# 34 more columns of the list by source placed by TensorE, 34 fewer scattered by GpSimd, in a graph and expert network

**Trace summary.** One profiled execution on the slowest core, in us unless ns is written; L12 is line 12 of the kernel. 1 busy time (PEld: TensorE's weight loads), 2 busy tenths in 40 slices (PEclk: granted clock), 3 DMA queues, 4 the chain that ended last, 5 costly groups with the idle time before them and its releaser, 6 DMA issues. The chain is left out here.

```text
span 6561.1 us, 95168 instructions
## 1 busy us (share of the span) xinstructions
PE 5051.6 (77%) x22209; PEld 3790.9 (58%) x22209; DVE 3822.5 (58%) x14518; ACT 2745.4 (42%) x8472; POOL 3840.1 (59%) x3897
## 2 busy tenths in 40 slices
PE   2368883997788429993888688857689997899798
PEld 0146662665566317772666466646456665899576
DVE  8557775234666561114888588861467745899422
ACT  0025654222444302222887488831311134899311
POOL 3777775775777657605777477746667720677000
PEclk9777885999878559996999799968889988555699
DMA  3013340101433325543444444431144420001000
GB/s 113 10 44 106 106 103 19 11 11 31 155 105 106 63 72 170 179 164 94 106 105 105 75 105 106 106 46 56 47 122 131 132 57 6 8 8 8 17 13 20
DMA packets 328600, 498.57 MB, mean 76 GB/s; under 512 B 111182, under 2 KB 232840, under 8 KB 328152
## 3 DMA queue, kind: packets, MB, share of 16 engines
q0 software_dynamic: 162112, 325.26, 20.7%
q1 hardware_dynamic: 157256, 153.67, 7.5%
q10 hardware_dynamic: 8784, 14.76, 0.6%
HBM read 421.78 MB, written 71.61 MB: 75 GB/s over the span
## 5 line engine op out<-in xcount | busy, mean ns | idle before, releaser
L985 PE MATMUL e_psO<-e_ROWS,e_S 128*128 128x257 f32 (+3 forms) x4080 | 1266.2, 438 | 4.7 <-DVE e_ROWS L1067 4.0
L890 POOL DMA_INDIRECT e_ROWS<-table,dst_other x880 | 845.4, 961 | 277.2 <-issue 230.6
L890 POOL DMA_INDIRECT e_ROWS<-table,src_other x840 | 816.8, 972 | 276.0 <-issue 235.4
L985 PEld LDWEIGHTS e_psO<-e_ROWS,e_S 128*128 128x128 f32 x4080 | 828.5, 236 | 77.1 <-DVE e_ROWS L1067 7.1
L942 ACT ACTIVATE e_VAL<-e_S,e_FAR 128x128 f32<-128x128 f32 x2160 | 696.2, 390 | 237.6 <-DVE e_FAR L1144 221.8
L1016 PE MATMUL e_psS<-ident,e_S 128*128 128x128 f32 x2040 | 510.2, 339 | 186.7 <-DVE e_S L1156 181.6
L900 ACT ACTIVATE e_ST<-e_psS 128x256 f32<-128x256 f32 x1020 | 388.1, 380 | 388.1 <-PE e_psS L1016 385.6
L1719 DVE SCALAR_TENSOR_TENSOR X<-m_psB,gates,X 128x256 f32 x275 | 133.1, 484 | 685.3 <-PE m_psB L1680 670.9
L1016 PEld LDWEIGHTS e_psS<-ident,e_S 128*128 128x128 f32 x2040 | 280.1, 168 | 424.6 <-DVE e_S L1156 377.7
L1000 PEld LDWEIGHTS e_psZ<-e_NB,e_ST 128*128 128x128 f32 x2400 | 392.1, 233 | 206.4 <-issue 202.1
L177 POOL DMA_INDIRECT dst_table<-dst_rec,dst_row x391 | 389.4, 996 | 176.6 <-issue 118.0
(11 more groups left out here) (526 smaller groups left out, 10542.7 us busy)
## 6 DMA issues: line engine op xcount, KB each, us to landing
m_W<-in_mW SPq DMA_DIRECT2D x64, 1024.0 KB, 5.4
e_ROWS<-table,src_other POOLq DMA_INDIRECT x1260, 2.8
e_ROWS<-table,dst_other POOLq DMA_INDIRECT x880, 2.8
src_table<-os_fill ACTq DMA_DIRECT2D x20, 672.0 KB
e_FE<-src_table SPq DMA_DIRECT2D x210, 64.0 KB
m_XR<-rows SPq DMA_DIRECT2D x32, 256.0 KB
results<-m_Y SPq DMA_DIRECT2D x32, 256.0 KB, 2.2
rows<-e_zeros SPq DMA_DIRECT2D x12, 640.0 KB
```

Of the source, the lines that this page charges most:

```text
L890: pool.indirect_dma_start(out=ROWS[:, v, i, :], out_offset=None, in_=table, in_offset=bass.IndirectOffsetOnAxis(ap=other[:, c:c + 1], axis ...
L985: ins = pe.matmul(psO[:, v % 2, i % each, 0:tw], S[:, v, i, :], ROWS[:, v, i, :], start=(shared or i == 0), stop=(shared or i == G - 1))
```

**Timings so far.**

| | us |
|---|---|
| time, median of 3 (6556.58 to 6562.43) | 6561.86 |
| the profiled execution's own time | 6562.92 |
| its span in the trace | 6561.1 |
| granted TensorE clock, mean | 0.833 |
| busy over the span: PE, PEld, DVE, ACT, POOL | 5051.6, 3790.9, 3822.5, 2745.4, 3840.1 |
| "od": POOL's first instruction | 98.89 |
| "od": POOL's first scatter | 99.81 |
| "od": the first test of the ranking, DVE | 138.91 |
| "od": the last predicated copy of the ranking starts | 221.30 |
| "t0": first scatter | 283.29 |
| "t0": last scatter | 428.46 |
| "e0": first matmul | 441.62 |
| the 238 scatters of both stages: busy, idle before them | 252.2, 77.6 |
| one column's two writes by DVE, from one `pick` to the next | 0.60 |
| one matmul of a column (each column is two), in a run of 11 | 0.39 |

**Reference program.**

```python
x = x + _L0_gnn_ref(_layernorm(x), edge_index, ...)    # sums over src of e[edge] * h[dst[edge]]
x = x + _L0_ffn_ref(...)
x = x + _L1_gnn_ref(_layernorm(x), edge_index, ...)    # again over src
x = x + _L1_ffn_ref(...)
x = x + _L2_gnn_ref(...)                               # over dst
...
hp = jax.ops.segment_sum(e[:, None] * h[dst], src, num_segments=n_nodes)
```

**Change tried.** The columns of the list by source are divided anew. Columns are dealt in four runs: by TensorE in "od", by TensorE in "t0", by GpSimd in "od", by GpSimd in "t0".

| columns | before | after |
|---|---|---|
| TensorE in "od" | 75 | 100 |
| TensorE in "t0" | 78 | 87 |
| GpSimd in "od" | 124 | 106 |
| GpSimd in "t0" | 114 | 98 |

In "od" each of the 25 ranking steps of VectorE is followed by three columns, not two.

```diff
-IN_TABLE = 78
-IN_LIST = 124
+IN_TABLE = 87
+IN_LIST = 106
...
             for b in range(NT):
                 place(b, b % 2)
                 if spread:
-                    spread.dve(dve, 2)
+                    spread.dve(dve, 3)
...
             if spread:
-                spread.pe(pe, 2 * NT)
+                spread.pe(pe, 3 * NT)
...
-                cuts = [0, 3 * NT, 3 * NT + IN_TABLE, 3 * NT + IN_TABLE + IN_LIST, m]
+                cuts = [0, 4 * NT, 4 * NT + IN_TABLE, 4 * NT + IN_TABLE + IN_LIST, m]
```

**After the run.** Faster: a run takes 0.77% less time than it did.

| | before | after |
|---|---|---|
| time, median of 4 runs, us | 6559.22 | 6508.77 |
| ratio of times, 95% interval | | 0.9923 (0.9909 to 0.9936) |
| span of the profiled execution, us | 6561.1 | 6501.7 |
| ranking stage "od": one step of the ranking, us | 3.36 | 3.93 |
| "od": end of the last scatter, us | 277.90 | 237.83 |

The change makes the kernel 0.77% faster, about 50 us. By the two traces the ranking stage gives 282.75 - 249.45 = 33.3 us and the table stage 147.97 - 127.76 = 20.2 us. One of the four executions after was a slow one, 8848.08 us at a granted clock of 0.611 where the other three had 0.839 to 0.842 (6503.6 to 6511.28 us); the ratio leaves it out.

A forecast was written before the change was run, and what follows sets the result against it. The prediction took GpSimd's scatters to bound the ranking and table stages: 6561.9 us less 20 us (table) and 8 us (ranking) gave 6534 us, 8 times in 10 between 6515 and 6545.

The forecast's parts named there:

- The direction: Whole kernel: faster by over 0.2% at chance 0.91, within 0.2% at 0.06, slower at 0.03.
- In both GpSimd's scatters end last.: Ranking and table stage: GpSimd's scatters finish last, with VectorE idle 52.03 us and 33.76 us.
- Table stage, 16 scatters fewer, 20 us, VectorE's slack shrinking to some 5 us.: Table stage: 16 scatters fewer at 1.26 us save 20 us; VectorE's slack of 33.76 us covers its added columns.
- Two scatters go with each step of 3.36 us.: Ranking: GpSimd is locked to the 25 steps, its two scatters a step taking 1.69 and 1.07 us.
- The third scatter at 1.7 us, so its end still meets the scan: again two scatters a step.: Ranking, step of 3.96 us: next scan starts 2.2 us behind the copy's end, so 50 scatters remain in the steps.
- Of 22.7 us 15 are given back: 8 us saved: Ranking: 18 scatters fewer give 22.7 us; 25 steps longer by 0.60 us cost 15 us, leaving 8 us.
- at most 14 us more: Ranking: up to 14 us more saved if the third scatter slips through in part of the steps.
- Nothing behind the two stages is changed.: After the ranking and table stages: nothing is changed, so no saving or cost was counted there.
- The prediction's way to a slower kernel, a lower granted clock: Later TensorE-bound stages, some 4000 us: clock 0.01 below 0.833 costs about 48 us, giving 6582 us; slower had chance 0.03.

**Why the kernel got faster by more than was predicted.**

The prediction was 6534 us, 28 us faster, with a range down to 6515 us; measured were about 50 us. The direction and the table stage were right. The ranking stage was wrong, and most of the gain lies there.

The main cause of the measured outcome, in numbers: the third pair of writes makes a ranking step of VectorE 3.93 instead of 3.36 us. The third scatter then starts ahead of the next scan and no longer 0.11 us behind its start, and three scatters of GpSimd pass in each step instead of two. GpSimd's loss to VectorE over the ranking stage falls from 21.5 to 4.5 us, 17 us, which come on top of the 22.7 us of 18 scatters fewer. This was shown from both sides. With all columns dealt as in the kernel before and only an unread third pair written in each step, pure added work, the kernel became 17.8 us faster (ratio 0.9975, 0.9966 to 0.9985) and the stage 15.8 us shorter. With the changed deal and the third pair moved out of the step, two scatters a step came back and the stage was 19.1 us longer than in the changed kernel. With one unread `pick`, half a pair, more in each step (3.50 us in most steps, 0.14 us more than before) the stage was already 12.0 us shorter, in one profiled execution.

Point by point:

- *"In both GpSimd's scatters end last."* Of the ranking and the table stage, and right before the change. After it this holds in the table stage (VectorE waits 7.46 us for the read-back). In the ranking stage VectorE ends at 244.55 us and GpSimd's last scatter at 237.83 us, yet the next stage starts at 249.45 us. Which of the two sets that is not quite settled. GpSimd's gap of 12.15 us is the same, 12.14 us, in the kernel with the third pair moved out of the step. There VectorE had been done for 23.47 us, and from the end of the last scatter at 256.91 us to 268.38 us no engine shows an instruction. This speaks for GpSimd.
- *Table stage, 16 scatters fewer, 20 us, VectorE's slack shrinking to some 5 us.* Right in the 20 us: 20.2 us. The slack came out at 7.46 us; the prediction's own terms, 33.76 - 20 - 5 to 7, give 7 to 9 us and not 5.
- *"Two scatters go with each step of 3.36 us."* Right: with the step kept at 3.37 us and 106 scatters it is still so.
- *"The third scatter at 1.7 us, so its end still meets the scan: again two scatters a step."* This is the step that failed. The prediction took any overlap with the scan for a hold until the predicated copy ends. The traces show two cases. A scatter that starts 0.11 us behind the scan's start (1.03 us long) is held until 0.04 us behind the copy's end and takes 1.69 us. One that starts 0.24 us ahead of the scan ends 0.80 us behind the scan's start and takes 1.04 us; one that starts 0.44 us ahead (the second step of the changed kernel) takes 1.24 us and ends at the same place. Its successor starts 0.07 us ahead of the copy and loses nothing, 0.96 us. With one unread `pick` more in each step of the kernel before, a scatter that starts 0.03 us ahead of the scan loses nothing either. So the third scatter of the changed kernel loses 0.1 to 0.3 us and does not wait for the copy's end. By the prediction's own figures it started some 0.5 us ahead of the scan, on the harmless side.
- *"Of 22.7 us 15 are given back: 8 us saved"*, that is, 18 scatters fewer less the 15 us by which the steps grow, and at most 14 us more. The stage gained 40.1 us up to the last scatter and 33.3 us to the begin of the next stage. Even the upper end, 8 + 14 = 22 us, only keeps GpSimd's loss at its value before; that the loss itself could fall, by 17 us, was not among the cases.
- 6.8 us were given back in a place that the prediction didn't know: between GpSimd's last scatter of the ranking stage and its first of the next one lie 12.15 us in the two kernels with 106 scatters, and 5.38 or 5.39 us in the four with 124. Why is open; no run was made for it. Without this the gain would have been larger by that much.
- *Nothing behind the two stages is changed.* In code, yes. The rest took 6124.5 us after and 6130.4 us before in the profiled executions, within what the same code varied by in the others (up to 6151.5 us). The prediction's way to a slower kernel, a lower granted clock, did not come: 0.841 against 0.833.

The Trainium skill, page "SBUF — State Buffer", section "Who interferes with whom", says that VectorE and GpSimd share one pair of ports to on-chip memory as an exclusive lock, and that issue order decides who blocks. The traces agree that each engine can hold up the other: a scatter is held to 0.04 us behind the copy's end on one side, and on the other a `pick` that starts 0.55 us behind a scatter is stretched from 0.28 to 0.43 us and ends 0.02 us behind the scatter's end. They do not agree that the order alone decides: the scatter that began 0.44 us ahead of a scan still took 1.24 instead of 0.96 us. The same section has the winner keep the pair for its whole instruction. Here the measurement decides otherwise for the scatter: a `pick` that starts 0.15 us behind a scatter of 1.06 us keeps its 0.28 us and ends inside it (kernel before, 212.29 and 212.14 us), and a predicated copy of 0.60 us ran wholly inside a scatter of 0.96 us, neither longer than without the other. Which part of a scatter can be held, or can hold, was not tested apart.

**What to carry to other kernels.**

Where two engines hinder each other and one runs a loop, the loss can be a matter of phase, as here, and not a fixed price for each piece of work. Find in the timeline how many instructions of the one pass in a period of the other, and ask what a longer or shorter period does to that number. Added work on an engine with slack can then make the kernel faster; the cheapest test is to add work that nobody reads. And when a row shows an instruction held up, note where it started against the one that held it, before the row is carried over to another start.

**What the runs showed of the hardware.**

- The scatters of GpSimd lock to VectorE's period with a fixed count: 2 a step at 3.36 us, 5 in two steps at 3.50 us (broken once, at a step of 3.85 us), 3 at 3.93 us and 3 at 4.52 us. At 3.36, 3.50 and 4.52 us the durations repeat to about 0.01 us over long stretches (1.69, 1.06 us; 1.33, 0.96, 1.18, 1.06, 0.96 us; 1.41, 1.06, 1.13 us).
- A shift of a scatter's start from 0.24 us ahead of a scan to 0.11 us behind it changes its duration from 1.04 to 1.69 us. One that starts 0.03 us ahead takes 0.96 us, so 0.14 us between two starts is worth 0.73 us.
- The gap at a barrier behind the last scatter was 5.38 us with 124 scatters and 12.15 us with 106, equal to 0.01 us within each group of kernels. What GpSimd does in it is not in the trace. In the kernel with 106 scatters and two pairs in a ranking step, DMA traffic ends within 1 us of the last scatter's end, and the gap goes on for 10 us more.
